# A new order of units in the four engine programs of a fused graph, LSTM and expert kernel

### What does this kernel compute?

```python
x = x + gnn(layernorm(x), adj, ...)        # x: (32, 256, 128)
x = x + ffn(layernorm(x), ...)

def gnn(x, ...):
    h = relu(einsum('ts,bsh->bth', adj, x @ Wg0 + bg0))
    h = relu(einsum('ts,bsh->bth', adj, h @ Wg1 + bg1))
    for p in range(1, 5):                  # windows of p tokens
        nw = 256 // p
        wins = h[:, :nw * p].reshape(32 * nw, p, 128)
        last = lstm_last(Wih[p-1], Whh[p-1], bih[p-1], bhh[p-1], wins)   # last hidden state
        h = h.at[:, arange(nw) * p + p - 1].set(last)
    return h

def ffn(x, ...):                           # one expert of 32 per token, by argmax
    idx = argmax(x @ router_w.T + router_b)
    h = relu(x @ W1[idx] + b1[idx])        # 128 -> 32
    return relu(h @ W2[idx] + b2[idx])     # 32 -> 128
```

### Which lines change?

The strings of the four engines are written in another order. The set of units on each engine is the same, and so is every unit's code.

```diff
--- before.py
+++ after.py
@@ -157,24 +157,24 @@
 
 ORDER = {
     "PE":
-        "warm10 t0 gb wc t2 t1 u0 t3 u1 u2 y0 y1 y2 z0 u3 z2 z1 a0 a1 y3 X00 z3 X10 a2 a3 X20 X30 X40 X50 Et0 X41  "
-        "H41 Ex0 X51 El0 H51 Eo0 Ew00 Ew01 Eb00 Eb01 X60 Et1 Eb02 X61 H61 Eb03 Ex1 X62 El1 H62 Eq00 Eo1 Eq01 Eq02  "
-        "Eb10 X63 Eb11 X64 Et2 H64 Eb12 Eq03 X65 Ex2 H65 Eb13 El2 X66 H66 Eq10 Eo2 Eq11 Eq12 Eb20 Et3 Eq13 Eb21 Eq20  "
-        "Eb22 Ex3 Eq21 Eb23 El3 Ew31 Eq22 Ew30 Eo3 Eq23 Eb30 Eb31 Eb32 Eq30 Eb33 Eq31 Eq32 Eq33",
+        "warm10 t0 wc t1 t2 gb t3 u1 u0 u2 y1 y0 z1 y2 z0 a1 z2 u3 a0 X10 y3 a2 z3 X00 a3 X20 X30 X40 X50 Et0 X41 H41  "
+        "Ex0 X51 El0 H51 Eo0 Ew01 Ew00 Eb00 Eb01 X60 Et1 Eb02 X61 H61 Ex1 Eb03 X62 El1 H62 Eq00 Eo1 Eq01 Eb10 Eb11  "
+        "X63 Et2 Eq02 X64 H64 Ex2 Eb12 X65 El2 H65 Eq03 Eo2 Eb13 X66 H66 Eq10 Eq11 Eb20 Eb21 Et3 Eq12 Eq13 Eb22 Eb23  "
+        "Ex3 Eq20 Ew31 El3 Eq21 Eq22 Eq23 Eo3 Ew30 Eb30 Eb31 Eb32 Eq30 Eb33 Eq31 Eq32 Eq33",
     "ACT":
-        "load table t0 wc gb t1 t2 y0 t3 lw0 adj y1 y2 a0 ew0 ew1 a1 y3 ew2 G00 G10 a2 T00 T10 a3 lw1 G20 G30 T20  "
-        "T30 lw2 G40 hb0 T40 G50 eb hb1 T50 G41 Ex0 hb2 T41 hb3 lw3 G51 Eo0 T51 lw4 Em00 G60 T60 Em01 Em02 ew3 G61  "
-        "Ex1 T61 Em03 G62 Eo1 T62 Em10 G63 T63 G64 T64 Em11 Em12 Ex2 G65 Em13 T65 G66 Eo2 T66 Em20 Em21 Ex3 Em22  "
-        "Em23 Eo3 Em30 Em31 Em32 Em33",
+        "load table t0 wc t1 gb t2 t3 y1 y0 adj y2 lw0 a1 G10 y3 a0 ew0 ew1 a2 T10 G00 a3 T00 G20 G30 T20 T30 hb0 hb1  "
+        "G40 T40 hb2 G50 eb G41 Ex0 T50 T41 hb3 lw1 lw2 lw3 G51 Eo0 T51 lw4 Em00 Em01 G60 T60 Em02 G61 Em03 Ex1 T61  "
+        "ew2 ew3 G62 Eo1 T62 Em10 Em11 G63 T63 G64 Ex2 T64 G65 Em12 T65 Em13 Eo2 G66 T66 Em20 Em21 Em22 Ex3 Em23 Eo3  "
+        "Em30 Em31 Em32 Em33",
     "DVE":
-        "ls0 ls1 ls3 ls2 u0 u1 u2 z0 u3 z1 a0 z2 eb0 a1 eb1 eb2 z3 C00 C10 a2 K00 a3 K10 eb3 C20 C30 K20 K30 eb4 C40  "
-        "Es0 K40 C50 En0 b1 K50 C41 Ex0 K41 Ep0 Eg0 Ec0 Er0 Eh0 C51 L41 K51 L51 Em00 Es1 C60 K60 L60 Em01 En1 Em02  "
-        "C61 Ex1 K61 L61 Ep1 Eg1 Ec1 Er1 Eh1 C62 Em03 K62 L62 C63 Em10 K63 L63 Es2 C64 En2 K64 L64 Em11 Em12 Ex2 C65  "
-        "Ef0 Ep2 K65 L65 Eg2 Ec2 Er2 Eh2 C66 K66 L66 Em13 Es3 Ef1 Em20 En3 Em21 Ex3 Em22 Ep3 Eg3 Ec3 Er3 Eh3 Em23  "
+        "ls1 ls0 ls2 u1 u0 u2 ls3 z1 z0 z2 a1 u3 C10 a0 eb0 z3 eb1 a2 C00 K10 a3 K00 C20 eb2 C30 K20 K30 eb3 C40 eb4  "
+        "K40 Es0 En0 C50 b1 C41 Ex0 K50 K41 Ep0 Eg0 Ec0 Er0 Eh0 C51 L41 K51 L51 Em00 Es1 C60 Em01 K60 L60 En1 Em02  "
+        "C61 Ex1 K61 Ep1 L61 Eg1 Ec1 Er1 Eh1 Em03 C62 K62 L62 Em10 Em11 C63 Es2 K63 L63 En2 C64 Ex2 K64 L64 Ep2 Eg2  "
+        "Ec2 Er2 Eh2 C65 K65 Ef0 L65 Em12 Em13 C66 K66 L66 Em20 Es3 Em21 Ef1 En3 Ex3 Em22 Em23 Ep3 Eg3 Ec3 Er3 Eh3  "
         "Ef2 Em30 Em31 Em32 Em33 Ef3",
     "Pool":
-        "const0 lp0 lp1 const1 lp2 gbias lp3 mask lw0a lw0b ew0a ew0b ew1a ew1b ew2a ew2b e10 lw1a lw1b e20 e11 e12  "
-        "e13 lw2a lw2b p0 hb0 hb1 e21 hb2 e22 hb3 e23 e30 e31 lw3a lw3b p1 ew3a lw4a e4 ew3b lw4b p2 p3",
+        "const0 mask lp1 lp0 lp2 lp3 gbias lw0a lw0b ew0a e10 e20 e21 e22 e11 e12 e13 p0 hb0 hb1 hb2 e23 const1 ew0b  "
+        "ew1a ew1b hb3 lw1a lw1b lw2a lw2b e30 e31 lw3a p1 lw3b lw4a lw4b ew2a ew2b ew3a ew3b e4 p2 p3",
 }
```

### Where does the old version spend its time?

How to read it: one execution, slowest core, us unless ns; L and a number is a source line. 1 busy time by engine, 2 the same in 40 slices (tenths; PEclk the granted TensorE clock), 3 DMA queues, 4 the chain that set the end, 5 groups by cost and what they waited for, 6 DMA issues and landing times.

```text
span 90.5 us, 1758 instructions; the slowest of 8 cores (89.1 to 90.5 us)
## 1 busy us (share of the span) xinstructions
PE 83.3 (92%) x576; PEld 73.9 (82%) x576; DVE 62.4 (69%) x172; ACT 51.3 (57%) x125; POOL 35.4 (39%) x77
## 2 busy tenths in 40 slices
PE   4999999869949999889999999999999999999970
PEld 1358998668928888769999998999999989999960
DVE  1057635279975798995898895759998698484640
ACT  0514361499999996847785474547673622415410
POOL 7019990199997879057430006630000002000000
PEclk9999999999999999999999999999999999999999
DMA  0798998800000000000000000000001001000201
GB/s 0 186 340 184 325 304 300 295 33 0 0 4 7 0 0 0 0 0 7 0 0 0 0 0 0 7 0 0 0 0 58 0 11 58 0 0 0 65 0 58
DMA packets 2715, 5.07 MB, mean 56 GB/s; under 512 B 433, under 2 KB 1170, under 8 KB 2578
## 3 DMA queue, kind: packets, MB, share of 16 engines
q1 hardware_dynamic: 2416, 4.56, 16.5%
q10 hardware_dynamic: 290, 0.39, 1.5%
HBM read 4.43 MB, written 0.52 MB: 55 GB/s over the span
## 4 chain that ended last, share of the span: by engine, by line
PE 70%; DMA 14%; ACT 4%; SPq 3%; DVE 3%; issue 2%; DVEq 0%
DMA ew_raw<-in_expert_w 14%; PE bank L525 7%; PE bank L526 7%; PE bank L527 7%; PE bank L636 6%; PE bank L781 4%; PE bank L782 4%; PE bank L785 4%; PE bank L647 4%; PE bank L763 4%; PE bank L681 3%; PE bank L682 3%; PE bank L686 3%; PE bank L692 2%; PE bank L577 2%
## 5 line engine op out<-in xcount | busy, mean ns | idle before, releaser
L881 ACT ACTIVATE gact<-bank,gbias 128x256 f32<-128x256 f32 (+1 forms) x52 | 21.4, 493 | 10.8 <-PE bank L686 7.8
L901 ACT ACTIVATE hm_hi<-bank 128x512 fp32r<-128x512 f32 x16 | 9.2, 595 | 6.2 <-PE bank L527 5.5
L928 DVE SCALAR_TENSOR_TENSOR hm_lo<-bank,hm_hi 128x512 fp32r<-128x512 f32 x16 | 10.7, 685 | 1.6 <-ACT hm_hi L901 1.5
L449 POOL TENSOR_TENSOR x2T<-h_of_p,xT 128x64 f32<-128x64 f32 (+6 forms) x18 | 7.0, 413 | 12.2 <-DVE h_of_p L1029 12.2
L421 POOL TENSOR_TENSOR ve<-mv,eps 128x2 f32<-128x2 f32 x8 | 1.8, 227 | 20.6 <-DVE mv L937 20.6
L781 PE MATMUL bank<-hm_hi,ew_hi 128*128 128x256 f32 x32 | 8.9, 302 | 0.0
L525 PE MATMUL bank<-xn2T_hi,ew_hi 128*128 128x256 f32 x24 | 8.8, 365 | 0.0
L782 PE MATMUL bank<-hm_hi,ew_lo 128*128 128x256 f32 x32 | 8.2, 279 | 0.0
L887 ACT ACTIVATE tc<-cell 128x256 f32<-128x256 f32 (+1 forms) x15 | 6.4, 434 | 2.8 <-DVE cell L1003 2.1
L429 POOL TENSOR_TENSOR lw_lo<-lw_raw,lw_hi 128x256 fp32r<-128x256 f32 x10 | 7.9, 802 | 0.0
L636 PE MATMUL bank<-h_of_p,lw_whole 128*128 128x256 f32 x28 | 6.8, 382 | 1.2 <-DVE h_of_p L1029 1.2
(11 more groups left out here) (140 smaller groups left out, 240.1 us busy)
## 6 DMA issues: line engine op xcount, KB each, us to landing
lw_raw<-in_lstm_w SPq DMA_DIRECT2D x5, 256.0 KB, 11.5
ew_raw<-in_expert_w SPq DMA_DIRECT2D x1, 1040.0 KB, 12.8
x_nat<-in_x_nat SPq DMA_DIRECT2D x2, 256.0 KB, 4.8
lw_whole<-in_lstm_w SPq DMA_DIRECT2D x2, 256.0 KB, 7.4
xT<-in_xT SPq DMA_DIRECT2D x1, 512.0 KB, 9.3
out_x<-x_nat SPq DMA_DIRECT2D x4, 128.0 KB, 1.9
adj<-in_adjT ACTq DMA_DIRECT2D x1, 256.0 KB, 6.1
gw<-in_gnn_w ACTq DMA_DIRECT2D x1, 128.0 KB, 4.9
```

What stands on the lines that cost most here:

```text
L881: nc.scalar.activation(gact[:, BUFFER[k], q, 0:N], gate_ps(k, i, q), ACT.Tanh if q == G_ else ACT.Sigmoid, bias=gbias[:, b:b + 1]).then_in ...
L901: nc.scalar.activation(hm_hi[i % NHM][:, :], mid_bank(k, j)[:, :], ACT.Relu).then_inc(hm_hi_ready, 1)
L928: return nc.vector.scalar_tensor_tensor(out=dst, in0=src, scalar=0.0, in1=hi.bitcast(F32), op0=ALU.max, op1=ALU.subtract)
```

### How long did it take before?

| | us |
|---|---|
| median of 3 runs | 92.02 (91.63 to 92.52) |
| span of the profiled execution, slowest core | 90.5 |
| spans of the eight cores | 89.1 to 90.5 |
| TensorE matmul busy | 83.3 (92%) |
| VectorE busy | 62.4 (69%) |
| ScalarE busy | 51.3 (57%) |
| GpSimd busy | 35.4 (39%) |

### What was expected?

The prediction took the kernel to be bound by TensorE after about 41 us. From 92.02 us it took off 0.1 us for the front gain and added 1.1 us for the Et1 stall: 93.0 us, range 91.1 to 94.1.

### What happened to the run time?

New time over old: 1.048, so slower.

The changed kernel takes 96.80 us (median of 4 runs, 95.48 to 96.92) against 91.82 us before: a ratio of 1.048, 95% interval 1.040 to 1.057. It is slower by 5.0 us. The ratio is formed from the fast executions alone, without the one of 96.92 us, and so is lower than the quotient of the two medians.

The account below looks back on a forecast made before the run.

Parts of the forecast that it names:

- The direction: Whole kernel: slower, at chance 0.40, against faster 0.33 and within one per cent 0.27.
- TensorE is fed without a break after about 41 us, so only the waits before that count: After about 41 us TensorE bounds the kernel and no matmul is removed, so only earlier waits can be won or lost.
- The gain ahead of the second pair's first product (X50): At the start of X50 on TensorE: near 26.9 us against 27.00 us, a gain of 0.1 us.
- TensorE's two front waits: Idle 1.19 us before 18.84 us and 1.18 us before 27.00 us; if both vanish, 2.4 us won, 90.7 us total.
- The length of GpSimd's queue: GpSimd from the end of p0's power at 30.77 us: 11.8 us of work, so 42.5 us at the earliest.
- The stall of TensorE for that queue at the second block's transpose (Et1), 1.1 us: At Et1, started at 41.00 us before: TensorE waits for GpSimd's adds about 1.1 us, which nothing later can recover.

### Why was the prediction wrong?

It forecast 93.0 us (91.1 to 94.1), slower by 1.0 us than the 92.02 us it started from; measured were 96.8 against 91.8 us. The direction held by luck, as the mechanism that was to give it is not there.

**The main cause.** The new order puts GpSimd's subtractions of two SBUF tensors beside VectorE's two-tensor operations on the critical chain. Seven groups of VectorE instructions between 32 and 40 us took 6.1 us where they had taken 3.2, and the first LSTM step of the p = 3 windows, for which TensorE waits at the end of them, started 1.5 us late although the chain's start was 1.6 us early. These subtractions form the low parts of the LSTM and expert weights. With the same orders, but memsets in place of 15 of the 18, the kernel took 91.17 us, 5.6 less than the changed kernel and 0.6% below the kernel before. With three useless subtractions put into an idle gap of GpSimd in the kernel before, it took 94.84 us; with three memsets of about the same length, 91.99. The control that would complete it, the kernel before with memsets in place of its own 15, took 93.65 us, for a reason of its own: a cast that the memsets locked out for 3.1 us.

The Trainium skill, SBUF — State Buffer, section Who interferes with whom, states that a VectorE instruction with two SBUF inputs contends with a GpSimd instruction that reads SBUF, not with one that only writes it. The traces agree: the three cell operations of 128x256 (ig, fc, cell) took 0.41 to 0.43 us each beside memsets, and 0.84 to 0.96 beside subtractions.

**TensorE is fed without a break after about 41 us, so only the waits before that count.** Half right. What is lost is indeed not made up: nothing later recovered it. But the part behind the first p = 3 step (X60) was not safe from loss: on cores at full clock it took 52.7 us against 50.9, since the subtractions for the later LSTM and expert weights ran beside VectorE's chain there too (on one of these cores two operations of an LSTM step took 1.04 and 0.93 us where they had taken 0.50 and 0.51, and one pair of the router 1.17 where it had taken 0.41). With memsets in their place it took 51.0.

**The gain ahead of the second pair's first product (X50).** Forecast at 0.1 us from counting ScalarE's units one after another; the cores at full clock won 1.3 us, and between the slowest cores it was 1.6 (27.00 against 25.36). The term was mis-sized. Of TensorE's two front waits the one for ScalarE's relu, 1.19 us, was gone, and the one for VectorE's hidden states of the second pair shrank from 1.18 to 1.00. The prediction had two casts of expert weights (ew0 and ew1) as now standing ahead of ScalarE's relu of the third batch, but they stood ahead of it in the old order as well; what did change is that the gate activations of the first batch and a third cast moved behind it. It came at 19.37 us where it had been 21.48. The gain needs the new orders and GpSimd's subtractions out of the way, both. With three of them put back to 20 to 23 us it was gone (X50 at 25.9 us, against 24.6 in the changed kernel and 25.85 before), and with GpSimd's new string alone, the other engines as before, there was none either (25.8).

**The length of GpSimd's queue.** The prediction added up what GpSimd does between the power of the expert layer's first layer norm and the last adds that TensorE's transpose of the second block (Et1) needs, 11.8 us. That was about right. From the end of the power (29.0 us) to the end of the last add (42.0) 13.0 us passed; less 0.8 of waiting for VectorE and about 1.1 for the constants, that is 11.1 us of work. The low parts of the hidden states were shorter than counted (0.55 us each against up to 0.86), the adds longer (the first two 1.07 us against 0.8). It started 1.8 us earlier than forecast, by the gain at the front.

**The stall of TensorE for that queue at the second block's transpose (Et1), 1.1 us.** This is the step that failed. No such wait is in the trace: on cores at full clock Et1 follows X60 by 1.45 us in both kernels. GpSimd's last adds themselves waited 0.81 us for VectorE, and TensorE lost its time in two waits for VectorE ahead of that, 1.63 us at the first one-hot transpose and 1.85 us before X60. I had treated GpSimd as a queue with fixed durations beside a VectorE with fixed durations; the two were not independent.

**What the forecast left out.** The clock. On three of eight cores the granted clock fell to 0.50, on the slowest after a stretch in which TensorE was busy for 3.23 of 6 us; this cost the two with the fall right after X60 1.1 us, and the time is that of the slowest core. The execution without any fall took 95.48 us.

What stays open: how much of the 5.0 us a GpSimd order could win back without leaving the subtractions out. Moving three of them to 20 to 23 us did not help (95.45 us, as much as the changed kernel at full clock): the stretch from X50 to X60 became 1.5 us shorter, and X50 came 1.3 us later, since VectorE's two-tensor operations stood there too (0.94 us each). When the clock falls stays open as well: a core with nearly the same stretch behind it, busy for 3.28 of 6 us, kept it.

### What carries over to other kernels?

An order of units is not free even where no one waits for the moved unit: place GpSimd's long instructions that read SBUF beside VectorE work that reads PSUM, or beside slack, never beside the critical chain's two-tensor operations. When VectorE's busy time grows with the same instructions, look up what GpSimd ran beside the ones that grew. The test is cheap: put instructions of the suspected kind, whose results nobody reads, into an idle gap, and a write-only kind of the same length as the control.

### What did the runs show of the hardware?

A run of GpSimd instructions without a gap can keep one VectorE instruction out until the run ends: two 128x32 operations took 4.49 us (0.43 us before) beside eight GpSimd instructions in a row, and a 96x192 cast took 3.11 us (0.61 us before, 0.26 with GpSimd idle) beside back-to-back memsets. The Trainium skill, SBUF — State Buffer, section Who interferes with whom, calls the shared ports an exclusive lock, and says of VectorE's two-port modes that whoever issues first has them for the whole instruction while the other fully blocks. Taken instruction by instruction this would give, as an estimate, at most one GpSimd instruction of wait, 0.85 us, for each VectorE instruction. The input-gate and forget-gate products (0.96 us beside the three useless subtractions, 0.54 more than alone) fit that; these two do not, and here the measurement decides.

Which VectorE instruction suffers depends on what GpSimd does: memsets left two-tensor operations at 0.42 us but blocked the cast. The same section of the Trainium skill says that VectorE's copies and casts can run in a two-port mode and then contend with GpSimd; the cast agrees if it ran in one, which the trace does not show.

Not every pair suffers. In the kernel before, beside GpSimd's run of six subtractions from 18.00 to 23.29 us, VectorE operations that read PSUM and one SBUF tensor kept their 0.41 to 0.42 us, while one of two SBUF tensors took 0.83 us at 24.03 us beside the next subtraction. Another of two SBUF tensors, started at 22.27 us just ahead of the last of the six, kept its 0.42 us, and that subtraction took 1.01 us instead. Beside GpSimd's small adds of 128x20 the two 128x32 operations kept their 0.43 us.
